# Chain of blocks of 32: the layer norm of a tile two tiles later, keys loaded three tiles ahead, solving shifted by one step

**Trace summary.** How to read it: one execution, slowest core, us unless ns; L and a number is a source line. 1 busy time by engine, 2 the same in 40 slices (tenths; PEclk the granted TensorE clock), 3 DMA queues, 4 the chain that set the end, 5 groups by cost and what they waited for, 6 DMA issues and landing times. The chain is left out here.

```text
span 2981.5 us, 51155 instructions
## 1 busy us (share of the span) xinstructions
PE 2511.4 (84%) x17736; PEld 1173.8 (39%) x17736; DVE 2020.8 (68%) x3773; ACT 1451.7 (49%) x1827; POOL 311.4 (10%) x650
## 2 busy tenths in 40 slices
PE   4504566767999993999999999999999999996787
PEld 4403455654656551233233332332323333323666
DVE  6476422234545444999899898998989989962544
ACT  4401233232333321366666666666666666674433
POOL 2400033340122121000000000000000000002000
PEclk9756887658999995699999999999999999998999
DMA  3353443321111213110100101001010110100000
GB/s 128 128 128 87 128 116 98 107 58 49 36 36 40 66 36 95 47 30 16 30 23 22 30 15 30 20 25 30 16 30 16 28 30 16 29 5 6 14 22 21
DMA packets 127953, 140.70 MB, mean 47 GB/s; under 512 B 27489, under 2 KB 103522, under 8 KB 127074
## 3 DMA queue, kind: packets, MB, share of 16 engines
q1 hardware_dynamic: 127714, 137.43, 16.1%
HBM read 82.43 MB, written 54.53 MB: 46 GB/s over the span
## 5 line engine op out<-in xcount | busy, mean ns | idle before, releaser
L1368 DVE TENSOR_REDUCE e_mx<-e_psM 128x1 f32<-128x512 f32 x2048 | 1315.6, 686 | 133.2 <-PE e_psM L1480 126.4
L1455 ACT ACTIVATE e_Pt<-e_psS 128x1024 f32<-128x1024 f32 x1024 | 992.6, 1021 | 528.3 <-PE e_psS L1489 525.0
L1480 PE MATMUL e_psM<-e_XS,e_QS 96*128 96x512 bf16 x2048 | 724.6, 393 | 35.0 <-DMA e_XS<-xp 25.3
L1489 PE MATMUL e_psS<-e_QS,e_XS 128*128 128x512 bf16 x2048 | 612.1, 381 | 15.0 <-issue 13.4
L1500 PE MATMUL e_psO<-e_Pt,e_Vh 128*32 128x512 f32 x4096 | 548.2, 607 | 0.7 <-ACT e_Pt L1455 0.7
L1480 PEld LDWEIGHTS e_psM<-e_XS,e_QS 96*128 96x128 bf16 x2048 | 197.9, 97 | 674.9 <-DVE e_mx L1368 472.5
L1489 PEld LDWEIGHTS e_psS<-e_QS,e_XS 128*128 128x128 bf16 x2048 | 197.8, 99 | 217.0 <-ACT e_Pt L1455 28.3
L734 DVE COPY d_S<-d_psS 16x128 f32<-16x128 f32 x126 | 35.4, 281 | 225.8 <-PE d_psS L849 225.0
L1131 ACT ACTIVATE m_sg<-m_psG 128x512 f32<-128x512 f32 x64 | 38.2, 597 | 278.2 <-PE m_psG L1187 278.2
L1500 PEld LDWEIGHTS e_psO<-e_Pt,e_Vh 128*32 128x32 f32 x4096 | 80.8, 108 | 215.3 <-issue 213.7
L1430 POOL TENSOR_TENSOR e_M<-e_mneg,e_one 128x16 bf16<-128x16 f32 x32 | 7.1, 221 | 1450.3 <-DVE e_mneg L1373 1450.3
(11 more groups left out here) (235 smaller groups left out, 2404.3 us busy)
## 6 DMA issues: line engine op xcount, KB each, us to landing
e_QS<-qp SPq DMA_DIRECT2D x192, 64.0 KB, 2.5
e_XS<-xp SPq DMA_DIRECT2D x192, 64.0 KB, 2.5
kv<-a_vs SPq DMA_DIRECT2D x8, 1024.0 KB, 5.2
d_kn<-kv SPq DMA_DIRECT2D x32, 256.0 KB, 3.0
d_tbd<-tn SPq DMA_DIRECT2D x128, 64.0 KB, 2.2
d_kg<-kv SPq DMA_DIRECT2D x64, 128.0 KB, 2.6
vx<-m_vst SPq DMA_DIRECT2D x8, 1024.0 KB, 6.2
e_Vh<-vx SPq DMA_DIRECT2D x32, 256.0 KB, 2.8
```

The costliest lines, as they stand in the source:

```text
L1368: v.reduce_max(mx[r % 2][:, t, q:q + 1], psM[place(t * NQC + q) % MB][:], AX.X).then_inc(max_used, 1)
L1455: a.activation(Pt[kt % 2][:, half * 2 * QC:(half + 1) * 2 * QC], psS[half][:].rearrange("p a c -> p (a c)"), ACT.Exp, scale=float(d) ** -0 ...
L1480: t_.matmul(psM[at % MB][:], QS[r % RING][0:KR, t * P:(t + 1) * P], XS[r % RING][0:KR, q * QC:(q + 1) * QC], start=True, stop=True).then_i ...
L1489: last = t_.matmul(psS[half][:, q], XS[r % RING][:, kt * P:(kt + 1) * P], QS[r % RING][:, q0:q0 + QC], start=True, stop=True)
```

**Old kernel.**

| | us |
|---|---|
| time, median of 3 (lowest, highest) | 2990.03 (2973.15, 2995.96) |
| profiled execution: time, its span | 2983.3, 2981.5 |
| busy PE, DVE, ACT, POOL | 2511.4, 2020.8, 1451.7, 311.4 |
| first to last value product of the chain (starts) | 351.1 to 654.1 |
| in 346 to 656 us: PE, DVE, ACT, POOL busy | 225.64, 82.20, 99.63, 99.71 |
| in 346 to 656 us: granted clock, share of full speed | 0.74 |

**Reference program.**

```python
def step(S, inp):
    k_t, v_t, q_t = inp
    S = lam * S
    u = beta * (v_t - jnp.einsum('kv,k->v', S, k_t))
    S = S + k_t[:, None] * u[None, :]
    o = jnp.einsum('kv,k->v', S, q_t)
    return (S, o)
...
x_act = jnp.tanh(x)
static_out = jnp.einsum('bld,ed->ble', x_act, W)
q = to_heads(x_act); k = q; v = to_heads(static_out)
o_dyn = _gated_delta_rule(q, k, v, lam, beta, d)
y = static_out + o_dyn
mu = jnp.mean(y, axis=-1, keepdims=True)
var = jnp.mean(jnp.square(y - mu), axis=-1, keepdims=True)
return (y - mu) * jax.lax.rsqrt(var + LN_EPS) * ln_gamma + ln_beta
...
x = x + _L0_attn_ref(_layernorm(x), ...)
x = x + _L0_ffn_ref(_layernorm(x), ...)
```

**Modification.** The normalization of tile i moves from step 1 of tile i+2 to step 2 of tile i+3; the output of tile i from step 3 of tile i+1 to step 0 of tile i+2; its moments from step 0 to step 1, its residual moments from tile i+3 to step 2 of tile i+4. `rs1` and `nm1` get two buffers. GpSimd scales the raw updates before the Newton steps. The natural rows of keys and values get six buffers for four and are loaded three tiles ahead. TensorE solves one step earlier, and ScalarE keeps the solved keys in steps 1 and 3, ahead of its copy of the state, for steps 2 and 3 after it. The clearing of `tbd` is split in four, two parts on VectorE and two on GpSimd.

```diff
@@ -531,7 +531,7 @@
     NI = L // P
     NS = P // WT
     NN = NI * NS
-    RN = 4
+    RN = 6
     with ExitStack() as c:
         sb = lambda n, s, dt=F32: c.enter_context(nc.sbuf_tensor("d_" + n, s, dt))
         ps = lambda n, s: c.enter_context(nc.psum_tensor("d_" + n, s, F32))
@@ -544,13 +544,13 @@
         S = sb("S", [P, B, QD, 4 * d]); whole = sb("whole", [P, P])
         un = sb("un", [P, 2, B, D]); tu = sb("tu", [P, B, D]); Y = sb("Y", [P, 2, B, D]); gam = sb("gam", [P, D])
         st = [sb(f"st{i}", [P, B, 6]) for i in range(2)]; mv = sb("mv", [P, B, 2]); ti = sb("ti", [P, B], I32); tw = sb("tw", [P, B])
-        ve = sb("ve", [P, B]); tj = sb("tj", [P, B], I32); mneg = sb("mneg", [P, B]); rs1 = sb("rs1", [P, B]); nm1 = sb("nm1", [P, B])
+        ve = sb("ve", [P, B]); tj = sb("tj", [P, B], I32); mneg = sb("mneg", [P, B]); rs1 = sb("rs1", [P, 2, B]); nm1 = sb("nm1", [P, 2, B])
         psX = [ps(f"psX{b}", [P, QD, P]) for b in range(B)]
         psU = [ps(f"psU{i}", [P, NW, D // 2]) for i in range(2)]
         psS = ps("psS", [P, B, QD, 256])
         kn_loaded = [sem(f"kn_loaded{i}") for i in range(RN)]; t_loaded = [sem(f"t_loaded{i}") for i in range(2)]
         kg_loaded = [sem(f"kg_loaded{i}") for i in range(2)]
-        started = sem("started"); zeroed = sem("zeroed"); kd_ready = sem("kd_ready")
+        zeroed = sem("zeroed"); cleared = [sem(f"cleared{b}") for b in range(B)]; kd_ready = sem("kd_ready")
         x_done = [sem(f"x_done{b}") for b in range(B)]; x_kept = [sem(f"x_kept{b}") for b in range(B)]
         u_done = sem("u_done"); u_kept = sem("u_kept"); faded = sem("faded")
         s_done = sem("s_done"); s_kept = sem("s_kept"); s_kept2 = sem("s_kept2")
@@ -577,9 +577,11 @@
 
         @block.sync
         def _(sp):
-            def load_natural(i):
+            def load_rows(i):
                 for b in range(B):
                     sp.dma_start(kn[:, i % RN, b].rearrange("p h n -> p (h n)"), rows_of(kv, b, i)).then_inc(kn_loaded[i % RN], 16)
+
+            def load_inverse(i):
                 for b in range(B):
                     src = rows_of(tn, b, i)
                     for cc in range(NW):
@@ -605,24 +607,30 @@
                 for b in range(B):
                     sp.dma_start(un[:, i % 2, b], rows_of(uu, b, i)).then_inc(un_loaded[i % 2], 16)
 
-            sp.wait_ge(zeroed, 1)
-            load_natural(0)
+            load_rows(0)
             load_windows(0)
-            load_natural(1)
+            load_rows(1)
+            for i in range(2):
+                for b in range(B):
+                    sp.wait_ge(cleared[b], i + 1)
+                load_inverse(i)
             sp.dma_start(gam[:], W["gamma"].to_broadcast([P, D])).then_inc(p_loaded, 16)
+            load_rows(2)
             for i in range(NI):
                 if i >= 1:
                     sp.wait_ge(s_done, 4 * NS * i)
                 if i + 1 < NI:
                     load_windows(i + 1)
-                if i >= 1:
-                    store_raw(i - 1)
                 if i + 2 < NI:
                     for b in range(B):
                         sp.wait_ge(x_done[b], i + 1)
-                    if i >= 2:
-                        sp.wait_ge(y_ready, i - 1)
-                    load_natural(i + 2)
+                    load_inverse(i + 2)
+                if i >= 1:
+                    store_raw(i - 1)
+                if i + 3 < NI:
+                    if i >= 3:
+                        sp.wait_ge(y_ready, i - 2)
+                    load_rows(i + 3)
                 if i >= 1:
                     load_raw(i - 1)
             store_raw(NI - 1)
@@ -649,14 +657,14 @@
             def steps(i):
 
                 pool.wait_ge(begun, i + 1)
-                r = tj[:].bitcast(F32)
+                r, rs = tj[:].bitcast(F32), rs1[:, i % 2]
                 for _ in range(3):
                     ch.link(g_.tensor_tensor(tw[:], r, r, ALU.mult))
                     ch.link(g_.tensor_tensor(tw[:], tw[:], ve[:], ALU.mult))
                     ch.link(g_.tensor_scalar(tw[:], tw[:], -0.5, 1.5, ALU.mult, ALU.add))
-                    ch.link(g_.tensor_tensor(rs1[:], tw[:], r, ALU.mult))
-                    r = rs1[:]
-                g_.tensor_tensor(nm1[:], mneg[:], rs1[:], ALU.mult).then_inc(stats1, 1)
+                    ch.link(g_.tensor_tensor(rs, tw[:], r, ALU.mult))
+                    r = rs
+                g_.tensor_tensor(nm1[:, i % 2], mneg[:], rs, ALU.mult).then_inc(stats1, 1)
 
             def add_output(i):
                 xs = X4[:, :, i]
@@ -664,32 +672,35 @@
                 ch.link(g_.tensor_tensor(Y[:, i % 2], Y[:, i % 2], gam[:].unsqueeze(1).to_broadcast([P, B, D]), ALU.mult))
                 g_.tensor_tensor(xs, xs, Y[:, i % 2], ALU.add).then_inc(x1_done, 1)
 
+            for i in range(2):
+                g_.memset(tbd[:, i, 1].rearrange("p w f n -> p (w f n)"), 0.0).then_inc(cleared[1], 1)
             decayed(0)
             decayed(1)
             pool.wait_ge(p_loaded, 16)
-            for i in range(NI + 2):
+            for i in range(NI + 3):
                 if i + 2 < NI:
                     decayed(i + 2)
-                if 2 <= i:
-                    steps(i - 2)
                 if 1 <= i <= NI:
                     scale_raw(i - 1)
-                if 2 <= i:
-                    add_output(i - 2)
+                if 2 <= i < NI + 2:
+                    steps(i - 2)
+                if 3 <= i:
+                    add_output(i - 3)
 
         @block.vector
         def _(dve):
             v = nc.vector
-            v.memset(tbd[:].rearrange("p i b w f n -> p (i b w f n)"), 0.0).then_inc(zeroed, 1)
+            for i in range(2):
+                v.memset(tbd[:, i, 0].rearrange("p w f n -> p (w f n)"), 0.0).then_inc(cleared[0], 1)
             v.tensor_scalar(whole[:], ident[:], lam_c[:], None, ALU.mult)
             v.memset(S[:], 0.0).then_inc(zeroed, 1)
-            dve.wait_ge(zeroed, 2)
+            dve.wait_ge(zeroed, 1)
             for h in range(4):
                 r = slice(32 * h, 32 * h + 32)
                 for b in range(B):
                     v.tensor_copy(S[r, b, :, h * d:(h + 1) * d],
                                   ident[r, 32 * h + d:32 * h + 32].unsqueeze(1).to_broadcast([32, QD, d])).then_inc(zeroed, 1)
-            dve.wait_ge(zeroed, 2 + 4 * B)
+            dve.wait_ge(zeroed, 1 + 4 * B)
             dve.sem_inc(s_kept, 1)
             ch = Chain(dve, chain)
 
@@ -734,15 +745,17 @@
                             last = v.tensor_copy(*own_block(h))
                         last.then_inc(s_kept, 1)
                     if w == 0 and i >= 2:
+                        output(i - 2)
+                    if w == 1 and i >= 2:
                         of_output(i - 2)
-                    if w == 1 and i >= 3:
-                        of_residual(i - 3)
-                    if w == 3 and i >= 1:
-                        output(i - 1)
+                    if w == 2 and i >= 4:
+                        of_residual(i - 4)
+            output(NI - 2)
             of_output(NI - 2)
-            of_residual(NI - 3)
+            of_residual(NI - 4)
             output(NI - 1)
             of_output(NI - 1)
+            of_residual(NI - 3)
             of_residual(NI - 2)
             of_residual(NI - 1)
 
@@ -765,7 +778,7 @@
                 act.wait_ge(stats1, i + 1)
                 for b in range(B):
                     y = Y[:, i % 2, b]
-                    last = a.activation(y, y, ACT.Identity, bias=nm1[:, b:b + 1], scale=rs1[:, b:b + 1])
+                    last = a.activation(y, y, ACT.Identity, bias=nm1[:, i % 2, b:b + 1], scale=rs1[:, i % 2, b:b + 1])
                 last.then_inc(normed1, 1)
 
             for b in range(B):
@@ -777,16 +790,19 @@
                     a.activation(us[:, n % 2], psU[i % 2][:, w], ACT.Copy, scale=push[:]).then_inc(u_kept, 1)
                     if w == 0 and i >= 1:
                         keep_raw(i - 1)
+                    if w == 1 and i + 1 < NI:
+                        keep_x(i + 1, 0)
+                    if w == 2 and i >= 3:
+                        normalize(i - 3)
+                    if w == 3 and i + 1 < NI:
+                        keep_x(i + 1, 1)
                     if n < NN - 1:
                         act.wait_ge(s_done, 4 * (n + 1))
                         for h in range(2, 4):
                             last = a.activation(*own_block(h), ACT.Copy)
                         last.then_inc(s_kept2, 1)
-                    if w >= 2 and i + 1 < NI:
-                        keep_x(i + 1, w - 2)
-                    if w == 1 and i >= 2:
-                        normalize(i - 2)
             keep_raw(NI - 1)
+            normalize(NI - 3)
             normalize(NI - 2)
             normalize(NI - 1)
 
@@ -794,19 +810,23 @@
         def _(pe):
             t_ = nc.tensor
 
-            def solve(i, b, q):
-
-                if q == 0:
+            def solve(p):
+
```

(25 more changed lines are left out.)

**Outcome.** Run time went down by 2.5%.

The changed kernel took 2909.97 us (median of 4 runs, 2909.27 to 2921.22) against 2989.08 us before (median of 4, one execution more than in the table of the time before): ratio 0.9752, 95% interval 0.9706 to 0.9797, 79 us less. The profiled executions are 62 us apart (2983.3 and 2921.22 us); the profiled one is the longest of the four changed runs, so the trace shows a little less than the usual gain. In the changed kernel a tile's moments are taken two tiles after it, as before, and its normalization comes three tiles after it instead of two.

A forecast was written before the change was run, and what follows sets the result against it. The prediction took TensorE's once-a-tile stop behind ScalarE's normalization to bound the chain. Chain 94 us saved, start about 3 gained, tail about 7 lost: 90 us, 2990 to 2900 us, 8 in 10 between 2878 and 2950.

The forecast's parts named there:

- What bounds the chain: Chain of 64 steps: TensorE stops once a tile behind ScalarE's normalization, 57.1 us in 13 waits, costing idling and slow clock.
- Keys and solving: In the chain, keys loaded a tile earlier and solving one step earlier take away a 0.84 us wait per tile.
- The pace, 13.0 us a tile, 94 us saved: Chain tiles go from 19.7 us to 13.0 us each, 14 x 6.7 = 94 us saved; undisturbed steps give 12.4.
- The clock: In the chain, half-speed stretches at 0.50, 20 us a tile, could spoil the gain: upper part of the range.
- Start and tail: Start gains about 3 us, half the clearing moving to GpSimd; tail loses about 7, three tiles left to normalize.
- The sum: Whole kernel: 90 us saved, 2990 - 90 = 2900 us, 8 in 10 between 2878 and 2950.
- The stronger rival: Clock stays at 0.50 through the whole chain, 19 to 20 us a tile, 3005 us; within 1% 0.06, slower 0.01.

**Why the prediction was right, and where it missed.**

The main cause of the 79 us: before, TensorE stood still once a tile for ScalarE's scaled update, which stood behind a normalization that waited for GpSimd's roots, 57.1 us in 13 waits. After each stop TensorE ran on at half clock for a while, and the mean granted clock of the chain was 0.75; with fewer stops it was 0.84. In the changed kernel this wait is gone. Two parts of the change share that. With the later normalization alone (old keys and solving) the kernel took 2936.0 us for 2984.3, and this wait was gone; with the earlier keys and solving alone it took 2948.7 us, and the wait was down to 29.6 us. (These and the two further kernels below were run together on one chip, where the kernel before took 2984.3 us; the changed kernel was not run beside them, and its 79 us are against 2989.1 us.)

- **What bounds the chain.** The prediction named the stop behind ScalarE's normalization, 57.1 us, and said that it costs twice, in idling and in clock. That held: in the profiled pair the chain became 65.9 us shorter, 45.5 us of it less idling and 20.5 us less matmul time at a granted clock of 0.84 for 0.75.
- **Keys and solving.** The prediction named for this part only the wait for the solved keys, 0.84 us per tile, which is 12 us in 14 tiles. As a price of the part this is too small. Alone it saved 36 us. GpSimd had waited for keys (167.3 us in 15 waits) before it could begin the roots; with keys early it waited for the moments instead, and TensorE's stops fell from 57.1 to 29.6 us. Beside the later normalization it gave the chain no more than that: 245.3 us without this part and 237.2 with it, one trace each. So the sum did not suffer from it.
- **The pace, 13.0 us a tile, 94 us saved.** This is the term that missed: the profiled chain gave 65.9 us. Undisturbed tiles ran in 12.4 us, even faster than forecast. But beyond the 0.6 us a tile that it added to this pace, the prediction had nothing else that would stop the chain. VectorE's output now waited for GpSimd's addition of two tiles earlier, 25.5 us in 7 waits, because Y has two buffers and the addition comes last in a tile's work of GpSimd, behind a scaling that waits for the raw updates. The change moved that addition a whole tile later and the output only one step. With a third buffer alone the chain fell from 237.2 to 207.7 us, and with the addition moved ahead alone to 206.1 us, in both with a mean clock of 0.96 to 0.97. With the third buffer TensorE's matmul time in the chain fell from 201.0 to 178.9 us and its idle time from 36.0 to 28.1, so most of what the stops had cost was clock. The forecast pace is there once this wait is gone. From the first to the last value product there are 63 steps, so 13.75 tiles behind the first two and not the 14 that the prediction counted, and 13.0 us a tile means 27 + 13.75 x 13 = 206 us. (By the same count the tiles before had taken 20.1 us each and not 19.7, and the saving would have been 97 us, a slip of 3 us.)
- **The clock.** The prediction named half-speed stretches as what could spoil the result. It priced the half clock behind a stop, but for the long stretch at 0.50 it gave no cause. The runs showed one: in the changed kernel and in those with three buffers and with the addition ahead each half-speed stretch of the chain behind its start began at a stop of TensorE of 1.77 to 4.09 us, and in the kernel before the long one began at a stop of 6.5 us. The Trainium skill, "TensorE: Matmul & The Clock Gate", Part 1, says that "activity releases the throttle". The traces agree only in part: in the kernel before the clock stood at 0.50 from 566 to 626 us with TensorE busy 18 of every 20 us.
- **Start and tail.** Up to the first value product the forecast was 3 us gained, and 3.3 us were measured; between the last value product and the next phase 7 us lost, and 6.2 us were measured.
- **The sum.** Forecast 90 us and 2900 us, with 2878 to 2950 us as the range; measured 79 us and 2910 us. The profiled pair shows 62 us. The other three runs of the changed kernel were 11 us shorter than the profiled one and left no trace; how much of that is clock in the chain is open.
- **The stronger rival,** that the chain stays at half clock and the change gains nothing, did not come: each half-speed stretch behind the start began at a stop, and most of the stops were gone. Its price was also too high: at half clock the changed kernel ran 252 matmuls in 20 us, 17.8 us a tile and not the 19 to 20 us that this rival had.

**What to carry to other kernels.**

When a piece is moved later in one queue, follow its buffer to the next writer. The reader that frees the buffer moves later too (here GpSimd's addition, by a whole tile), and the stop may come back in another engine's queue. When the chain is a loop of small products, price a stop by its idle time and by what TensorE loses in clock behind it. In an in-order queue put work that frees something ahead of work that waits for a transfer: here that alone took the chain from 237 to 206 us.

**What the runs showed of the hardware.**

**Short stops cost clock, and the clock can stay low while TensorE is busy.** With the earlier keys and solving alone TensorE had 13 stops of 2.26 to 2.28 us, and at each the clock fell to half; after those between 400 and 500 us it stayed there about 7 us. One of them, with the fading product at half clock behind it and at full clock two steps later:

```profile
438.31 0.67 PE L866 MATMUL d_psS<-d_us,d_kg 32*128 32x64 f32 x16 [2.28 <-ACT d_us L788]
...
440.36 2.08 PE L852 MATMUL d_psS<-d_S,d_whole 128*128 128x128 f32 x8
...
449.00 1.16 PE L852 MATMUL d_psS<-d_S,d_whole 128*128 128x128 f32 x8
```

The shortest such stop of the changed kernel, and the only one of the kernel with three buffers:

```profile
562.08 0.43 PE L847 MATMUL d_psU<-d_S,d_xt 128*32 128x64 f32 x16 [1.77 <-DVE d_S L745]
```

```profile
411.16 0.65 PE L847 MATMUL d_psU<-d_S,d_xt 128*32 128x64 f32 x16 [1.96 <-DVE d_S L745]
```

The clock does not fall at a fixed point of the stop: with three buffers it fell 0.6 us before the stop's end and stayed at half until about 428 us; in the changed kernel it fell 1.4 us behind the end of the stop of 1.77 us. Stops of 1.05 us, such as the one at 547.94 us with three buffers, were followed by no fall. In the changed kernel TensorE had 19.53 us busy of 20 in a stretch at 0.50 throughout. How long the half clock lasted differed: in the changed kernel about 7 us behind the stop that ended at 406.89 us, about 24 us behind the one that ended at 483.67 us.

**Small operations of VectorE were held up beside GpSimd.** In the changed kernel the 128x2 operation that negates the mean always took 0.17 us. In the kernel with three buffers it took 0.62 us on average. The timelines of VectorE and of GpSimd in that kernel, around the longest stop in its chain:

```profile
408.63 0.17 DVE L725 TENSOR_SCALAR d_ve<-d_mv 128x2 f32<-128x2 f32 x1
408.83 1.21 DVE L726 TENSOR_SCALAR d_mneg<-d_mv 128x2 f32<-128x2 f32 x1
...
410.53 0.58 DVE L745 COPY d_S<-d_psS 16x128 f32<-16x128 f32 x2
```

```profile
408.75 1.27 POOL L673 TENSOR_TENSOR X<-X,d_Y 128x512 f32<-128x512 f32 x1
```

The small operation, 1.21 us for 0.17, ends as GpSimd's addition ends (408.75 + 1.27 = 410.02), and the copy of the state, on which TensorE waits, stands behind it. The moments had also begun 1.30 us late, waiting for the roots. All 16 of these operations in that kernel agree: the six of 0.17 us had none of GpSimd's large operations (128x256 and 128x512) beside them; the six of 1.19 to 1.21 us began at most 0.11 us behind the start of such an addition and ended 0.02 to 0.03 us behind its end; the four of 0.42 to 0.43 us began beside GpSimd's scaling of keys. In the changed kernel none of the 16 met a large one. With the addition moved ahead two small operations of one tile took 1.12 and 1.23 us beside the two operations of GpSimd's addition, and TensorE's stop of 2.65 us followed. The Trainium skill, "SBUF — State Buffer", in the section "Who interferes with whom", has it that certain operations of VectorE, `tensor_scalar` among them, can, in their two-port modes, take the port pair that GpSimd uses, and that whichever comes second waits for the whole instruction of the other. The rows agree in that each of the six long delays lasts to the end of GpSimd's operation. They show that the delay goes with the overlap; that the shared ports are the reason no run here shows.
